# Corner weights and indices streamed per row from DRAM, dt*u on VectorE, and a residual sum in one operation

## The edit

Four parts. (1) The corner weights `wts` and indices `idx` of the next image are stored to DRAM at the end of the positions stage, and SP loads one row of each per chunk; the DVE copy of indices and the ACT copy of weights fall away. (2) dt*u goes from POOL to DVE, after pair 6 of the chunk before. (3) `base` is loaded during the second phase of the convolution stage, as two transfers of 64 partitions. (4) The residual sum is one DVE operation a chunk, and `base` is stored in 8 transfers, one per turn and image half.

```diff
-def stage_norm_and_positions(nc, io, keep, img, wts, idx):
+def stage_norm_and_positions(nc, io, keep, img, wts, idx, spill=False):
...
+                if spill:
+                    sp.wait_ge(s["steps"], STEPS_OF_INDEX)
+                    sp.dma_start(io["irows"], idx[:, 0:H * TAPS]).then_inc(s["plan_stored"], 16)
+                    sp.wait_ge(s["steps"], STEPS_OF_ALL)
+                    sp.dma_start(io["wrows"], wts[:, :]).then_inc(s["plan_stored"], 16)
+                    sp.wait_ge(s["plan_stored"], 32)
                 sp.wait_ge(s["table_stored"], 16 * 8)
...
+                for half in range(2):
+                    sp.dma_start(base[half * C:(half + 1) * C, :], io["x1"][img][:, half * HALF:(half + 1) * HALF])\
+                        .then_inc(s["base_loaded"], 16)
+                sp.wait_ge(s["base_loaded"], 32)
...
-                for q in range(2):
-                    sp.dma_start(part(base, q), in_dram(io["x1"][img], q)).then_inc(x1_loaded[q], 16)
-                for q in range(2):
-                    sp.wait_ge(s["y_added"], 2 * q + 2)
-                    sp.dma_start(in_dram(io["basebuf"], q), part(base, q)).then_inc(s["base_stored"], 16)
-                sp.wait_ge(s["base_stored"], 32)
+
+                @turns(sp, TURNS)
+                def _(i):
+                    after(sp, s["y_added"], Q * (i + 1))
+                    for half in range(2):
+                        sp.dma_start(io["basebuf"][:, bass.ds(Q * i * N + half * HALF, Q * N)],
+                                     base[half * C:(half + 1) * C, bass.ds(Q * i * N, Q * N)])\
+                            .then_inc(s["base_stored"], 16)
+                sp.wait_ge(s["base_stored"], 16 * 2 * TURNS)
...
-                for q in range(2):
-                    pool.wait_ge(x1_loaded[q], 16)
-                    pool.tensor_tensor(part(base, q), part(base, q), part(y, q), ALU.add).then_inc(s["y_added"], 1)
-                    pool.wait_ge(s["y_added"], 2 * q + 1)
-                    pool.tensor_tensor(part(base, q), part(base, q), part(y, q), ALU.add).then_inc(s["y_added"], 1)
...
+                    for q in SLOTS:
+                        dve.scalar_tensor_tensor(out=base[:, chunk(i, q)], in0=y[:, chunk(i, q)], scalar=2.0,
+                                                 in1=base[:, chunk(i, q)], op0=ALU.mult, op1=ALU.add)\
+                            .then_inc(s["y_added"], 1)
...
+                def load_indices(x):
+                    if x.ahead(-2).there:
+                        for third in range(THIRDS):
+                            of_row_apart(sp, x.ahead(-2), third)
+                    sp.dma_start(now[:, x.slot, :], io["irows"][:, x.row(TAPS)])\
+                        .then_inc(s[f"now_loaded{x.slot}"], 16)
+
+                def load_weights(x):
+                    apart(sp, "weighted", THIRDS * (x.g - 1))
+                    sp.dma_start(wrow[:, x.slot, :], io["wrows"][:, x.row(4 * TAPS)])\
+                        .then_inc(s[f"wrow_loaded{x.slot}"], 16)
...
                     for p in range(PAIRS):
+                        if p == 2 and fills:
+                            load_weights(x)
+                        if p == 3 and fills and x.ahead(-1).there and coming.there:
+                            load_indices(coming)
...
-                def take_weights(x):
-                    wait(act, "weighted", THIRDS * (x.g - 1))
-                    act.activation(wrow[:, x.slot, :], wts[:, x.row(4 * TAPS)], ACT.Copy).then_inc(s["wrow_ready"], 1)
...
+                def dt_u(x):
+                    apart(dve, "dt_ready", x.g + 1)
+                    dve.tensor_tensor(as_view(dtu[:, x.slot, :], x), as_view(dt[:, x.slot, :], x), view(xm, x),
+                                      ALU.mult).then_inc(s["dtu_ready"], 1)
...
-                def indices(x):
-                    if x.ahead(-2).there:
-                        for third in range(THIRDS):
-                            of_row(dve, x.ahead(-2), third)
-                    dve.tensor_copy(now[:, x.slot, :], idx[:, x.row(TAPS)]).then_inc(s["now_ready"], 1)
...
                         if coming.there and p == 5:
                             finish_dt(coming)
+                        if coming.there and p == 6:
+                            dt_u(coming)
...
-                def dt_u(x):
-                    apart(pool, "dt_ready", x.g + 1)
-                    pool.tensor_tensor(as_view(dtu[:, x.slot, :], x), as_view(dt[:, x.slot, :], x), view(xm, x),
-                                       ALU.mult).then_inc(s["dtu_ready"], 1)
...
                     if tap == 0:
-                        apart(pool, "now_ready", x.g + 1)
+                        apart(pool, f"now_loaded{x.slot}", 16 * x.half)
...
-                        if coming.there and p == 5:
-                            dt_u(coming)
```

More of the change, by code:

```diff
@@ L203, in stage_norm_and_positions @@
     PAR = H * 2 * TAPS
+    STEPS_OF_INDEX, STEPS_OF_ALL = 16, 21
     with ExitStack() as ctx:
@@ L220, in stage_norm_and_positions @@
         names = ("x_loaded", "cst_loaded", "pad_ready", "norm_ready", "group_ready", "rows_ready", "pos_ready",
-                 "base_ready", "steps", "table_stored") + STAT_SEMS
+                 "base_ready", "steps", "table_stored", "plan_stored") + STAT_SEMS
         with phase(nc, *names) as (block, sems):
@@ L456, in _, with stage_conv_groupnorm @@
                                 .then_inc(s["samples_ready"], 1)
-def stage_conv_groupnorm(nc, io, keep, img, y):
+def stage_conv_groupnorm(nc, io, keep, img, y, base):
     eps = keep["eps5"]
@@ L514, in _ @@
                                       ALU.subtract, ALU.mult).then_inc(s["norm_ready"], 1)
-        names = ("cst_loaded", "conv_ready", "y_ready", "aff_ready", "out_ready") + STAT_SEMS
+        names = ("cst_loaded", "conv_ready", "y_ready", "aff_ready", "out_ready", "base_loaded") + STAT_SEMS
         with phase(nc, *names) as (block, sems):
@@ L584, in stage_layernorm_in_proj @@
         names = ("cst_loaded", "mean_ready", "dev_ready", "sq_ready", "var_ready", "ln_ready", "rstd_ready",
-                 "h_ready", "proj_ready", "xm_ready", "hs_ready", "pad_ready", "x1_loaded0", "x1_loaded1",
-                 "y_added", "base_stored")
+                 "h_ready", "proj_ready", "xm_ready", "hs_ready", "pad_ready", "y_added", "base_stored")
         with phase(nc, *names) as (block, sems):
             s = dict(zip(names, sems))
[L589 to L592, removed]
             SLOTS = range(Q)
@@ L844, in row, with stage_scans @@
         return slice(self.g * size, (self.g + 1) * size) if isinstance(self.g, int) else bass.ds(self.g * size, size)
-def stage_scans(nc, io, keep, xm, nxt=None, img=0, wts=None, idx=None):
+def stage_scans(nc, io, keep, xm, nxt=None, img=0):
     LAG = 3
@@ L889, in stage_scans @@
             + tuple(f"c_loaded{p}" for p in range(PAIRS)) \
-            + ("wc_loaded", "now_ready", "wrow_ready", "weighted", "turned", "samples_ready", "conv_steps", "row_ready",
+            + ("wc_loaded", "now_loaded0", "now_loaded1", "wrow_loaded0", "wrow_loaded1", "weighted", "turned", "samples_ready", "conv_steps", "row_ready",
                "xin_loaded0", "xin_loaded1", "row_stored0", "row_stored1")
@@ L904, in of_row, with of_row_apart @@
                 after(eng, gathered[x.slot * THIRDS + third], 16 * PART * (img * (DIR * LCH // 2) + x.half))
+            def of_row_apart(eng, x, third):
+                after_apart(eng, gathered[x.slot * THIRDS + third], 16 * PART * (img * (DIR * LCH // 2) + x.half),
+                            s["passed"])
             def view(a, x):
@@ L986, in _ @@
                 if fills:
+                    load_indices(Chunk(0, 0, 0))
+                    load_indices(Chunk(0, 0, 1))
                     sp.dma_start(wc[:, :], io["wc"]).then_inc(s["wc_loaded"], 16)
@@ L1206, in weigh @@
                         if n == 0:
-                            wait(act, "wrow_ready", x.g + 1)
+                            wait(act, f"wrow_loaded{x.slot}", 16 * x.half)
                         if n % (4 * PART) == 0:
@@ L1225, in fill @@
                         weigh(one, 4 * p if p < 6 else 24 + 6 * (p - 6), 4 * p + 4 if p < 6 else 30 + 6 * (p - 6))
-                    if p == 7:
-                        take_weights(x)
                     if p == 1 and two.there:
@@ L1333, in body @@
                                 add_x(x.ahead(-2))
[L1334 to L1339, removed]
                 finish_dt(Chunk(0, 0, 0))
+                dt_u(Chunk(0, 0, 0))
                 mul_b(Chunk(0, 0, 0), 0)
@@ L1366, in body @@
                 def body(x):
-                    coming = x.ahead(1)
                     for p in range(PAIRS):
@@ L1375, in body @@
                                            hc[:, p, :], ALU.mult).then_inc(s["hc_ready"], 1)
-                        if coming.there and p == 5:
-                            dt_u(coming)
                     if fills:
```

(10 more changed lines are left out.)

## What the kernel has to compute

```python
x = x + _L0_conv_ref(_gn(x), ...)   # deformable 3x3 convolution, bilinear samples
x = x + _L1_conv_ref(_gn(x), ...)   # convolution block with a selective scan
# layer 0: off = einsum(x, w_grid) + b_grid -> positions px, py; floor, 4 corners
return tap(x0, y0, wx0 * wy0) + tap(x1, y0, wx1 * wy0) + tap(x0, y1, wx0 * wy1) + tap(x1, y1, wx1 * wy1)
# layer 1:
y = silu(group_norm(conv3x3(x)))
h = _ln(xb, ln1_g, ln1_b); xm, z = split(h @ in_proj_w); xm = silu(depthwise3x3(xm))
# four directions over the 16384 pixels, 16 states each
hst = hst * exp(d[..., None] * A) + (d * u)[..., None] * Bc[:, :, None, :]
out = einsum('bkdn,bkn->bkd', hst, Cc)
vss = xb + (_ln(sum of directions) * silu(z)) @ out_proj_w
return vss + y          # and xb is y: with the outer sum, x + 2*y + projection
```

## The kernel as it stood

| what | before |
|---|---|
| time, median of 3 runs | 39,879.76 us (39,875.57 to 39,884.44) |
| profiled execution, its own time | 39,917.78 us |
| its span | 39,916.0 us |
| DVE busy | 34,977.6 us (88%) |
| POOL busy | 31,005.5 us (78%) |
| PE busy | 26,718.3 us (67%) |
| ACT busy | 26,172.3 us (66%) |
| DMA, mean rate | 166 GB/s |
| index copies on DVE (L1310) | 896, 1,699.5 us, 162 ns the shortest, 3,043 ns the longest |
| dt*u on POOL (L1352) | 1,024, 1,448.5 us, mean 1,415 ns |
| residual sum on POOL (L614 and L616) | 32, 286.4 us |
| transfers that fill the gather table | 2112 KB each, 15.4 us median to landing |
| DMA rate while the residual of one image is loaded and stored | 54 GB/s |

### Profiler output for the unedited kernel

One profiled execution on the slowest core, in us unless ns is written; L12 is line 12 of the kernel. 1 busy time (PEld: TensorE's weight loads), 2 busy tenths in 40 slices (PEclk: granted clock), 3 DMA queues, 4 the chain that ended last, 5 costly groups with the idle time before them and its releaser, 6 DMA issues. The chain is left out here.

```text
span 39916.0 us, 598931 instructions
## 1 busy us (share of the span) xinstructions
PE 26718.3 (67%) x136872; PEld 17863.1 (45%) x136872; DVE 34977.6 (88%) x32448; ACT 26172.3 (66%) x63618; POOL 31005.5 (78%) x18804
## 2 busy tenths in 40 slices
PE   4467765677657766577665776667766677656666
PEld 3335553445534554254543555435553455534443
DVE  2289996999969999599996999869997899969999
ACT  0058884688837788387873888648885588845554
POOL 6659994799938999299983999749995599946776
PEclk7788887888878888788887888888888788878777
DMA  3245653555535555355553555535554455534444
GB/s 108 81 147 188 193 193 119 169 190 193 194 100 187 190 194 194 102 184 192 193 182 111 185 192 194 172 120 187 193 193 141 149 188 193 193 118 148 164 164 158
DMA packets 2804971, 6642.75 MB, mean 166 GB/s; under 512 B 386139, under 2 KB 1164861, under 8 KB 2798149
## 3 DMA queue, kind: packets, MB, share of 16 engines
q1 hardware_dynamic: 2361924, 5426.55, 41.5%
q0 software_dynamic: 442368, 1208.55, 9.9%
HBM read 6028.43 MB, written 605.16 MB: 166 GB/s over the span
## 5 line engine op out<-in xcount | busy, mean ns | idle before, releaser
L1374 POOL TENSOR_TENSOR f_hc<-f_hs,f_hc 128x1024 f32<-128x1024 f32 x8192 | 19472.9, 2377 | 1206.3 <-DVE f_hs L1286 1070.0
L1286 DVE TENSOR_TENSOR_SCAN f_hs<-f_da,f_hs,f_pb 128x512 f32<-128x512 f32 x15872 | 19636.4, 1265 | 0.0
L1187 ACT ACTIVATE f_da<-f_dt,aneg 128x512 f32<-128x512 f32 x16384 | 10923.1, 714 | 5663.0 <-DVE f_hs L1286 5627.2
L1046 PE MATMUL f_pb<-f_parts,sel 96*128 96x512 bf16 x16384 | 6804.3, 434 | 8976.3 <-DVE f_hs L1286 8965.9
L1057 PE MATMUL f_py<-ident,f_hc 128*128 128x128 f32 x65536 | 9971.8, 303 | 214.1 <-DVE f_ybuf L1293 172.5
L1303 DVE TENSOR_TENSOR f_pb<-f_pb,f_dtu 128x1024 f32<-128x1024 f32 x8192 | 9909.3, 1210 | 169.9 <-POOL f_dtu L1352 102.7
L1057 PEld LDWEIGHTS f_py<-ident,f_hc 128*128 128x128 f32 x65536 | 8933.9, 158 | 1347.2 <-issue 915.9
L1361 POOL DMA_INDIRECT f_g<-table,f_now x8064 | 8154.5, 1011 | 1405.8 <-issue 1281.2
L1210 ACT ACTIVATE f_g<-f_g,f_wrow 128x64 f32<-128x64 f32 x32256 | 8381.9, 334 | 0.0
L1046 PEld LDWEIGHTS f_pb<-f_parts,sel 96*128 96x128 bf16 x16384 | 1560.6, 101 | 12886.5 <-DVE f_hs L1286 12456.2
L1083 PE MATMUL f_pcv<-f_smp,f_wc 128*64 128x128 f32 x16128 | 3084.4, 343 | 16.9 <-ACT f_smp L1218 16.9
(11 more groups left out here) (155 smaller groups left out, 20459.3 us busy)
## 6 DMA issues: line engine op xcount, KB each, us to landing
f_hc<-crows SPq DMA_DIRECT2D x8192, 512.0 KB, 3.5
ysum<-f_ybuf SPq DMA_DIRECT2D x1024, 256.0 KB, 4.6
f_ybuf<-ysum SPq DMA_DIRECT2D x768, 256.0 KB, 4.4
f_g<-table,f_now POOLq DMA_INDIRECT x8064
table<-a_rows SPq DMA_DIRECT2D x32, 2112.0 KB, 15.4
gatebuf<-e_gate SPq DMA_DIRECT2D x256, 256.0 KB, 2.1
g_sm<-ysum SPq DMA_DIRECT2D x256, 256.0 KB, 3.0
g_gate<-gatebuf SPq DMA_DIRECT2D x256, 256.0 KB, 5.0
```

The costliest lines, as they stand in the source:

```text
L1046: last = pe.matmul(pb[:, 2 * (p % 2) + j, :], sel[:, n:n + 1].to_broadcast([96, P]), parts[:, x.slot, :], start=True, stop=True)
L1187: act.activation(da[:, n % 4, :], dt[:, x.slot, :], ACT.Exp, scale=keep["aneg"][:, x.k * DST + n:x.k * DST + n + 1])\
L1286: dve.tensor_tensor_scan(turn(hs[:, n, :], x), turn(da[:, at, :], x), turn(pb[:, at, :], x), 0.0 if begins else hs[:, n, last_col:last_col ...
L1374: pool.tensor_tensor(hc[:, p, :], hs[:, 2 * p:2 * p + 2, :].rearrange("p a b -> p (a b)"), hc[:, p, :], ALU.mult).then_inc(s["hc_ready"], 1)
```

## Measured

Change in run time: -2.7%.

The kernel after takes 38,807.35 us (median of 4 runs, 38,793.0 to 38,808.58) against 39,879.74 us for the kernel before: a ratio of 0.973, with a 95% interval of 0.9713 to 0.9747.

The account below looks back on a forecast made before the run. GpSimd and VectorE were taken to pace the scan chunks, which hold most of the span. Terms: -1,030 + 80 - 640 + 105 = -1,485 us, giving 38,390 us, between 38,150 and 38,800.

Parts of the forecast that it names:

- the layer norm stage: Layer norm stage: load hidden in the convolution, sum on VectorE and spread stores end it about 80 us sooner, 640 us for 8 images.
- the cost of storing weights and indices: End of each position stage: storing 2.9 MB costs an estimated 15 us, 105 us for 7 images.
- The transfers per row: Scans: the small transfers for each row should land long before they are needed.
- the last image: Scans of the last image: bound by VectorE alone, it pays 128 x 0.62 = 80 us.
- the chunk of the scans: Scan chunks with a row of the next image: 1.15 us saved in each of 896, 1,030 us in all.
- the chunk then ends with VectorE: Scan chunk after the change: VectorE ends it at 29.9 us, GpSimd needs about 29.7, against 31.05 before.
- both engines pace the chunk: Scan chunks before the change: GpSimd and VectorE both set the pace, GpSimd by its work, about 31 us a chunk.
- the copy was waiting: Scans: VectorE's 1.85 us index copy of 9 elements was read as waiting; the cheapest such copy takes 0.16 us.
- never rests: Scans with a next image's row: GpSimd does 104 products in 400 us and waits 1.8 us in all.

## Looking back

### Why the prediction was wrong

**The cause of the outcome.** The kernel became 1,072 us faster. The residual's part alone (its load moved into the convolution stage, its sum moved from GpSimd to VectorE, its transfers split), put into the kernel before, gained 671.5 us and is the larger share. Of it, splitting the transfers by halves alone gained 385 us, by raising their rate from 54 to about 210 GB/s; the rest, 286 us, is the earlier load, the sum on VectorE and the stores made turn by turn, which no run took apart. Moving dt*u to VectorE gained 463 us (with dt*u alone put back, 39,270.5 us). Streaming the weights and indices cost 55.5 us, as with the rest of the change left away the two kernels stood at 39,270.5 and 39,215.0 us. Together 671.5 + 463 - 55.5 = 1,079 us, counted from the 39,886.5 us that the kernel before took beside these runs; the 7 us to 1,072 are between that median and the 39,879.7 us beside the kernel after. No run moved dt*u to VectorE with the index copies left in, so whether streaming was needed for those 463 us stays open.

**Right: the layer norm stage.** It was forecast to end 80 us sooner in each of 8 images, 640 us. It ended 84 us sooner in the traces, 669 us in all, and the run with the residual's part alone gained 671.5 us. The account (a store at 54 GB/s as the stage's tail, GpSimd's additions stretching VectorE's multiplications from 2.50 to 16.62 us) held: without the additions each took 2.50 us.

**Right: the cost of storing weights and indices was small**, but it was sized at 15 us an image, after a transfer into the gather table; the store of the weights landed in 6.9 us and the stage took 7 us more, 49 us in all instead of 105. The transfers per row were said to be in time, and leaving out all but the first four of an image changed nothing (38,802.8 us).

**Right, with a size: the last image** was to pay 80 us and paid 98.

**Wrong: the chunk of the scans.** The step that failed is "the chunk then ends with VectorE" at 29.9 us, 1.15 us less than before, which was to save 1,030 us in the 896 chunks that carry a row of the next image. The chunks did end with VectorE for the most part, but later, at about 30.5 us: the seven scan stages saved 579 us, 451 less than forecast. Three terms were missing or too small:

- A new wait for TensorE, 431.7 us against 61.0 before: 371 us. At the start of a chunk TensorE does a run of work that takes 5.1 us and ends with the broadcast that VectorE needs. Putting part of that run one pair later cut the wait to 47.8 us and the time by 319 us; so most of the missing gain is shown to be this. The wait goes with TensorE's clock, chunk by chunk: in the kernel after, the granted clock of the run was between 0.5 and 0.7 in 625 of 889 chunks, and VectorE waited in 622 of them; it was 1.00 in 264, and VectorE waited in none (the first chunk of each image is left out). With the run split it was at the lower level in 485 chunks, and VectorE waited in 131 of them. In the kernel before, the run was at the lower level in 106 chunks only, each with a wait, and at 1.00 in 783 without one. The six convolution products of the run take 1.54 us at the lower level, 1.2 GHz, and 0.87 at the upper. Why the low stretch fell on this run so much more often after the change is not shown; no run held the clock fixed, and the reordering was not tried on the kernel before.
- dt*u takes 863 ns in the mean and not 690: 1.03 to 1.07 us where the image is read by columns, 0.66 where by rows. It took 1.03 us by columns with an operand in PSUM as well, so this is not GpSimd's doing. In the 896 chunks that makes about 150 us. The trace of the kernel before had shown the difference already: there dt*u took GpSimd 1.55 us by columns and 1.28 by rows. The Trainium skill, "SBUF — State Buffer", "Door 1: The DMA port swizzle", has SBUF read in lines of 16 bytes, with a penalty for each access that crosses to a new line; reading by columns steps 512 bytes, and the trace agrees.
- VectorE's sum of dt and GpSimd's work exclude each other more than before: 792 ns instead of 692 in these chunks, 90 us.

Against them stand the wait for GpSimd's dt*u, 102.7 us, which went away and wasn't counted, and the index copies, which took 1.90 us in the mean and not 1.85, 42 us. All of it makes 371 + 150 + 90 - 103 - 42 = 466 us, against 451 missing; recorded durations overlap, so they don't close exactly.

**Half right: both engines pace the chunk, and the copy was waiting.** With dt*u back on GpSimd and no index copy on VectorE, nothing was gained: the sum of dt grew from 691 to 2,101 ns in the mean. The copy had been the place where VectorE waited for GpSimd. In that kernel VectorE also waited 215.6 us for TensorE, and the scans were no longer for it: such a wait costs time only where VectorE sets the pace. The 1.8 us read as all of GpSimd's waiting in 400 us is what stood before its products alone; before its gathers there were 20.4 us more, nearly all of it issue time and not waiting, so "never rests" held. What the prediction didn't draw from this is that the exclusion works in the other direction too. dt*u on VectorE, reading dt and u from SBUF, stops GpSimd's gather for most of its own length (1.92 us instead of 0.98). The Trainium skill, "GPSIMD Engine Reference", "Key points", says that GpSimd shares its SBUF interfaces with VectorE and contends with instructions that have two SBUF inputs; the trace agrees. With one operand in PSUM the gather took 0.98 us again and the kernel 101.5 us less. So this was worth 101.5 us, and it is not the main reason of the miss, as I had first believed after the result. It is not a fourth term beside the three either: what fell with it was above all VectorE's sum of dt, back at 683 ns in the mean from 780, which is the third.

### What to carry to other kernels

Where two engines both look fully busy, look for the operation whose duration varies (here 0.16 to 3.04 us for 9 elements): that is where one waits for the other, and removing it moves the wait to the next operation of its kind. After taking work from the engine that sets the pace, ask which in-order run on a third engine was in time at the old pace and is now late, and read its clock: here VectorE waited in 622 of the 625 chunks in which TensorE's run was at the lower level. And give a transfer an outermost dimension with many rows: with 2 in front, 8.4 MB an image took the whole stage at 54 GB/s.

### What the runs showed that I had not expected

- An operation on VectorE with two SBUF operands and one of GpSimd exclude each other in both directions, in the pairs seen here: the sum of dt took 2.51 us instead of 0.69 beside a product of GpSimd, and a gather of GpSimd 1.92 instead of 0.98 beside a dt*u of 1.04 us. With an operand in PSUM the gather kept its 0.98 us.
- TensorE's granted clock fell to 0.61 and 0.53 for some 4 us within a chunk, after TensorE had waited 1.91 us, although it is busy 70% of the span; where in the chunk that falls decides whether VectorE waits (622 of 625 chunks with the run at the lower clock, none of 264 with it at the upper).
- One reordering of six transposes gave 319 us; moving dt*u to VectorE had given 463.
